# Gated cross-attention with a 2:4-sparse FFN on eight cores: the pass that finds the softmax maxima reads rounded keys in row groups, and its results are read four PSUM banks at a time

## The chip, the cores and the metric

The kernel runs on one Trainium2 chip with all 8 NeuronCores. Two cores share one of the four batch entries: one takes the even queries, the other the odd ones, 256 queries each, and each runs the whole layer for its queries. The metric is the device time of the slowest core in microseconds. The kernel before took 237.75 us, the median of three runs (235.25 to 238.95).

## The reference, cut to what matters

```
x = x + tanh(g_xattn) * mha(layernorm(x), ctx, ctx)      # 16 heads of 32, 512 queries, 1601 keys, causal mask
x = x + tanh(g_ffn) * ffn(layernorm(x))                  # silu(x Wg) * (x Wu), keep the two largest of four, Wd
mha: scores = q k^T / sqrt(32); masked keys get -10000; softmax; times v   (q: normalised x; k = v = ctx)
```

The softmax subtracts a maximum per query. Any value close to the true maximum gives the same quotient, so the pass that looks for it may be less exact than the scores that are exponentiated.

## The kernel before, in words

**Attention** goes over 8 pairs of heads (`u`), and inside a pair over 13 tiles of 128 keys (`kt`), two tiles in a step, so 7 steps (the last has one tile, of 65 keys). Scores are made with keys on the partitions: `score` (L910 in the profile) multiplies 97 rows of `k_stack` (rounded keys, rounded keys again, the rests of the rounding, and a row of ones) with 97 rows of `q_stack` (rounded queries, their rests, rounded queries again, and a row with minus the maximum). ScalarE takes the exponential (L590), and `values` (L932) multiplies with the values into `ps_o`. `hide` (L920) adds the mask.

**The maximum pass** runs one pair ahead. `score_max` (L885) makes the same scores with queries on the partitions, 96 rows deep, in 7 chunks a head and 14 a pair (512, 512, 322 masked for the first 128 queries; 512, 512, 322, 256 masked for the others). The chunks go round three PSUM banks `ps_max`. VectorE reads each chunk alone (`read_max`, L674 or, masked, L671), and TensorE's chunk number c waits for the read of chunk c-3. The 14 chunks of pair u+1 lie among the steps of pair u by the table `CHUNKS_AT`, some before and one behind the `values` of a step. From pair 1 on, those of pair u+2 begin already in the last step of pair u. At step 5 VectorE joins the parts (L683), `max_row` (L894) transposes them into `ps_m`, and ScalarE copies the row into `q_stack` (L550). That copy is the last thing the next pair waits for, so the starts of L550 mark the periods.

**Keys.** For the first 4 pairs the host gives the keys three times over (`k3`), so that a load (k_raw in the profile), a rounding on ScalarE (L544) and a subtraction on GpSimd (L325) fill `k_stack` directly. For the others `kT` is loaded once, rounded and split into `kT_hi` and `kT_lo` (L524, L436), and SyncE's queue copies them into `k_stack` by DMA, three copies a head. SyncE issues its DMAs in program order; a wait in front of one holds all behind it.

**Order** is written out by hand for every engine; nothing is scheduled by a planner. The **FFN** follows the last pair; its weights come through the ring `w_raw`.

## Time and profile before

| | us |
|---|---|
| profiled execution, its own time | 236.5 |
| span of its slowest core (core 3) | 234.5 |
| spans of all cores | 226.0 to 234.5 |
| TensorE, busy | 206.1 (88%) |
| VectorE, busy | 153.3 (65%) |
| ScalarE, busy | 115.4 (49%) |
| GpSimd, busy | 102.2 (44%) |

A row of the timeline gives start, duration, engine, line, output and inputs, and how many instructions were merged. The duration of a matmul holds its way through the array, so two in a row overlap: the distance from start to start says what one costs. "PEld" is the weight load that goes with each matmul. "idle before" names what released an engine that had waited.

### The profile page before, as it was taken

What the parts mean: (1) busy time and instruction counts of PE and PEld (TensorE: products, weight loads), DVE (VectorE), ACT (ScalarE), POOL (GpSimd) and SP (SyncE); (2) the same over time, 40 slices, a digit from 0 to 9 for tenths busy, and PEclk for the clock granted to TensorE, in tenths of its full rate; (3) what the DMA queues carried; (4) which work ended last, traced back from release to release, by engine and by line L of the source; (5) the groups of instructions that cost most, each with busy time, mean ns of one, the idle gap of its engine ahead of it and who ended that gap; (6) DMA issues with size and microseconds to landing.
All of it is one profiled execution on the core that took longest, in us unless ns stands there. A gap on an engine that the chain in (4) does not pass through costs nothing.

```text
span 234.5 us, 3757 instructions; the slowest of 8 cores (226.0 to 234.5 us)
## 1 busy us (share of the span) xinstructions
PE 206.1 (88%) x1389; PEld 148.7 (63%) x1389; DVE 153.3 (65%) x342; ACT 115.4 (49%) x228; POOL 102.2 (44%) x76
## 2 busy tenths in 40 slices
PE   6269799999999999799999996899945986999985
PEld 2144456566656566465656552899945976998865
DVE  2779983786656686347663227693597796797832
ACT  2264495959448564245576979313706507403110
POOL 9199594676001400000053532972973964950000
PEclk9958999999999999859999999799995897999999
DMA  6889797800997999940002331009974000000002
GB/s 146 211 233 333 162 243 156 272 12 0 188 219 204 297 325 255 239 139 0 0 3 56 126 113 67 0 13 307 367 229 163 1 0 3 0 0 3 0 0 89
DMA packets 7178, 30.34 MB, mean 129 GB/s; under 512 B 1388, under 2 KB 2796, under 8 KB 5624
## 3 DMA queue, kind: packets, MB, share of 16 engines
q1 hardware_dynamic: 6584, 29.58, 44.3%
q10 hardware_dynamic: 576, 0.53, 1.0%
q8 instruction: 11, 0.18, 0.3%
q14 instruction: 7, 0.06, 0.1%
HBM read 23.45 MB, written 0.52 MB: 102 GB/s over the span
## 4 chain that ended last, share of the span: by engine, by line
PE 41%; DVE 30%; DMA 12%; ACT 10%; issue 4%; POOL 1%; SPq 1%; ACTq 0%
PE ps_o L932 15%; PE ps_max L885 10%; PE ps_s L910 8%; DMA k_stack<-kT_lo 6%; ACT w_late_hi L568 4%; DVE w_late_lo L769 4%; DMA w_raw<-w_up 3%; DMA x_sb<-x 3%; DVE beats L779 2%; DVE beats L778 2%; DVE kept L797 2%; DVE beats L780 2%; DVE wins L783 2%; PE ps_o L1055 2%; DVE max_part L674 2%
## 5 line engine op out<-in xcount | busy, mean ns | idle before, releaser
L590 ACT ACTIVATE probs<-ps_s 128x512 f32<-128x512 f32 (+4 forms) x98 | 48.3, 531 | 36.5 <-PE ps_s L910 20.1
L674 DVE TENSOR_REDUCE max_part<-ps_max 128x1 f32<-128x512 f32 (+1 forms) x80 | 49.2, 646 | 24.3 <-PE ps_max L885 23.7
L932 PE MATMUL ps_o<-probs,v_ones 128*33 128x256 f32 (+4 forms) x416 | 50.0, 360 | 0.0
L885 PE MATMUL ps_max<-k_stack,q_stack 96*128 96x512 f32 (+2 forms) x112 | 46.5, 450 | 4.0 <-DVE q_stack L655 1.9
L429 POOL TENSOR_TENSOR w_early_lo<-w_raw,w_early_hi 128x512 fp32r<-128x512 f32 x16 | 21.6, 1366 | 54.9 <-ACT w_early_hi L568 54.9
L429 POOL TENSOR_TENSOR w_late_lo<-w_raw,w_late_hi 128x512 fp32r<-128x512 f32 x24 | 35.9, 1532 | 17.5 <-ACT w_late_hi L568 17.5
L325 POOL TENSOR_TENSOR k_stack<-k_raw,k_stack 32x512 fp32r<-32x512 f32 (+4 forms) x25 | 31.5, 1284 | 13.6 <-ACT k_stack L544 13.4
L910 PE MATMUL ps_s<-q_stack,k_stack 97*128 97x256 f32 (+1 forms) x196 | 33.8, 291 | 0.1
L885 PEld LDWEIGHTS ps_max<-k_stack,q_stack 96*128 96x128 f32 x112 | 21.5, 203 | 18.5 <-issue 6.0
L932 PEld LDWEIGHTS ps_o<-probs,v_ones 128*33 128x33 f32 (+1 forms) x416 | 19.8, 111 | 19.8 <-issue 5.9
L910 PEld LDWEIGHTS ps_s<-q_stack,k_stack 97*128 97x128 f32 (+1 forms) x196 | 28.7, 191 | 3.4 <-ACT probs L590 1.4
L671 DVE CUSTOM_DVE_ANT_0 hidden_out<-ps_max,consts_sb 128x322 f32<-128x322 f32 (+1 forms) x32 | 14.6, 455 | 9.0 <-PE ps_max L885 8.7
L544 ACT ACTIVATE k_stack<-k_raw 96x512 fp32r<-96x512 f32 (+4 forms) x25 | 15.3, 628 | 8.7 <-DMA k_raw<-k 8.7
L568 ACT ACTIVATE w_late_hi<-w_raw 128x512 fp32r<-128x512 f32 x32 | 17.1, 619 | 0.0
L631 ACT ACTIVATE kept_hi<-kept 128x1024 fp32r<-128x1024 f32 x3 | 3.2, 1060 | 28.3 <-DVE kept L797 28.3
L436 POOL TENSOR_TENSOR kT_lo<-kT_raw,kT_hi 128x1024 fp32r<-128x1024 f32 (+1 forms) x4 | 7.0, 1766 | 19.8 <-ACT kT_hi L524 19.8
L1038 PE MATMUL ps_max<-xT_hi,w_late_hi 128*128 128x256 f32 x32 | 10.1, 317 | 6.0 <-DVE silu L809 6.0
L1038 PE MATMUL ps_max<-xT_hi,w_early_hi 128*128 128x256 f32 x32 | 10.3, 324 | 5.6 <-DVE silu L809 3.1
L953 PE MATMUL ps_o<-warm 128*128 128x512 bf16 x33 | 12.9, 484 | 2.3 <-DVE ps_o L647 2.3
L568 ACT ACTIVATE w_early_hi<-w_raw 128x512 fp32r<-128x512 f32 x16 | 9.6, 636 | 7.5 <-DMA w_raw<-w_gate 7.3
L1055 PE MATMUL ps_o<-w_late_hi,kept_hi 128*128 128x512 f32 (+1 forms) x32 | 12.1, 379 | 0.9 <-DVE kept_lo L802 0.9
L1055 PE MATMUL ps_o<-w_late_hi,kept_lo 128*128 128x512 f32 (+1 forms) x32 | 12.0, 376 | 0.0
(125 smaller groups left out, 382.5 us busy)
## 6 DMA issues: line engine op xcount, KB each, us to landing
k_raw<-k SPq DMA_DIRECT2D x8, 600.8 KB, 9.4
w_raw<-w_gate SPq DMA_DIRECT2D x4, 1024.0 KB, 8.7
w_raw<-w_up SPq DMA_DIRECT2D x4, 1024.0 KB, 9.7
w_raw<-w_down SPq DMA_DIRECT2D x4, 1024.0 KB, 8.5
v_ones<-v SPq DMA_DIRECT2D x4, 858.0 KB, 17.5
k_stack<-kT_hi SPq DMA_DIRECT2D x16, 200.2 KB, 8.7
kT_raw<-kT SPq DMA_DIRECT2D x2, 801.0 KB, 7.9
k_stack<-kT_lo SPq DMA_DIRECT2D x8, 200.2 KB, 9.0
```

Of the source, the lines that this page charges most:

```text
L325: eng.tensor_tensor(lo, k3_raw[2 * HD:3 * HD, r % 2, hh, a:b], lo.bitcast(F32), ALU.subtract).then_inc(k3_lo_ready, 1)
L429: pool.tensor_tensor(lo[:, s], w_raw[:, q % RAW_RING, s], hi[:, s].bitcast(F32), ALU.subtract).then_inc(w_lo_ready, 1)
L544: act.activation(k_stack[0:3 * HD, 2 * r + hh, a:b], k3_raw[:, r % 2, hh, a:b], ACT.Copy).then_inc(k3_hi_ready, 1)
L568: act.activation(hi[:, s], w_raw[:, q % RAW_RING, s], ACT.Copy).then_inc(w_hi_ready, 1)
L590: act.activation(probs[0:K, e % P_RING, :, q0:SQ], score_bank(u, kt)[0:K, :].rearrange("p (h q) -> p h q", h=2)[:, :, q0:SQ], ACT.Exp, sca ...
L671: dve.tensor_tensor_reduce(hidden_out[:, 0:w], bank[:, 0:w], hidden[:, MASK_W - w:], 1.0, -3e38, ALU.add, ALU.max, part).then_inc(max_read, 1)
L674: dve.tensor_reduce(part, bank[:, 0:w], AX.X, ALU.max).then_inc(max_read, 1)
L885: pe.matmul(bank[:, 0:w], q_stack[0:3 * HD, 2 * u + hh, P * t:P * t + P], k_stack[0:3 * HD, slot(2 * u + hh), a:a + w], start=True, stop=T ...
L910: last = pe.matmul(bank[0:K, SQ * hh:SQ * hh + SQ], k_stack[:, slot(h), P * kt:P * kt + K], q_stack[:, h, :], start=hh == 0, stop=hh == 1 ...
L932: last = pe.matmul(ps_o[u % 2][64 * hh:64 * hh + VW, q0:SQ], v_ones[0:K, g % 2, kt, 2 * (u % 2) + hh, 0:VW], probs[0:K, e % P_RING, hh, q0 ...
L1038: last = pe.matmul(bank[n % 2][:, SQ * mm:SQ * mm + SQ], w[:, c, 2 * d + mm, :], xx[:, c, :], start=mm == 0 and c == 0 and k == 0, stop=mm ...
L1055: last = pe.matmul(bank[:, 0:b - a], x[:, j, m, P * t:P * t + P], w[:, m, a:b], start=j == first and m == 0 and k == 0, stop=j == JB - 1 a ...
```

## The change

The tripled keys are gone. All four groups of four heads load `kT` in two halves and are rounded and split, and all of `k_stack` is filled by DMA: 48 copies of 200 KB in place of 24. `kT_raw` lies in slots 2 and 3 of the weight ring. The first group's queries reach `q_stack` through 12 DMAs on ScalarE's queue.

The maximum pass multiplies rounded keys with rounded queries alone, 32 rows deep, the rows where the head lies in `kT_hi` and `qT_hi`, so that the two heads of a pair lie in different row groups of the array. It has four rounds a pair. A round writes up to four banks: two chunks for each head. VectorE reads a round with one `tensor_reduce` over 2 x 1024 elements (rounds 0 and 2), with two masked reads of 322 and one reduction over 2 x 322 (round 1), or with two masked reads of 256 (round 3). A round waits until all of the round before is read. Round r of pair u+1 stands in step r of pair u. The fourth bank comes from `ps_o`, which has one bank now.

```diff
-M_BANKS = 3
+M_BANKS = 4
-WARM_LOAD, WARM_Q, WARM_CHUNK, WARM_ROW, WARM_NORM = 14, 1, 1, 4, 18
+WARM_LOAD, WARM_X, WARM_Q, WARM_ROUND, WARM_ROW, WARM_NORM = 14, 6, 2, 3, 4, 18
...
-    CHUNKS_AT = [3, 2, 2, 2, 2, 0, 3]
...
+    ROUNDS = [[(0, 0, 512), (0, 512, 512)], [(0, 1024, MASK_W), (1, 1024, MASK_W)],
+              [(1, 0, 512), (1, 512, 512)], [(1, EDGE, TRI)]]
...
+    ROUND_AT = {0: 0, 1: 1, 2: 2, 3: 3}
...
+    SPLIT_K = {(0, 4): (1, 0), (0, 6): (1, 1), (1, 6): (2, 0), (1, 8): (2, 1), (3, 5): (3, 0), (3, 7): (3, 1)}
...
+            load_k(0)
+            sp.dma_start(v_ones[:, 0, 0:4, :, :], v[0][:, 0:4]).then_inc(v_first, 16)
+            for j in range(2):
+                fill_hi(0, j)
+            for j in range(2):
+                fill_lo(0, j)
...
+            load_k(2)
+            fill_stack(1)
+            load_k(3)
+            fill_stack(2)
+            load_v(2)
+            for q in range(RAW_RING):
+                load_w(q)
+            fill_stack(3)
...
+            for half in range(2):
+                round_k(0, half)
+            round_groups(0)
             act.wait_ge(gates_loaded, 32)
             act.activation(tanhs[:, :], gates[:, :], ACT.Tanh).then_inc(tanh_ready, 1)
+            fill_first(0)
             copy_row(0)
+            fill_first(1)
...
+            def read_round(u, r):
+                dve.wait_ge(max_scored, ROUND_ENDS[-1] * u + ROUND_ENDS[r])
+                heads = ps_rounds[:, :, :].rearrange("p (h i) w -> p h (i w)", h=2)
+                part = max_part[:, u % 2, :, :]
+                if r in (0, 2):
+                    last = dve.tensor_reduce(part[:, :, r], heads, AX.X, ALU.max)
                 else:
+                    w, c = (MASK_W, 1) if r == 1 else (TRI, 4)
+                    for hh in range(2):
+                        last = dve.tensor_tensor_reduce(hidden_out[:, hh, 0:w], heads[:, hh, 0:w], hidden[:, MASK_W - w:], 1.0,
+                                                        -3e38, ALU.add, ALU.max, part[:, hh, c:c + 1])
+                    if r == 1:
+                        last = dve.tensor_reduce(part[:, :, 3], heads[:, :, 512:512 + MASK_W], AX.X, ALU.max)
+                last.then_inc(max_read, 1)
...
+            def score_round(u, r):
+                g = u // 2
+                if u % 2 == 0:
+                    if r == 0:
+                        pe.wait_ge(qg_hi_ready, TURN_OF[g] + 1)
+                    pe.wait_ge(k_hi_ready, 2 * g + min(r, 1) + 1)
+                if len(ROUNDS) * u + r >= 1:
+                    pe.wait_ge(max_read, len(ROUNDS) * u + r)
+                for i, (t, a, w) in enumerate(ROUNDS[r]):
+                    for hh in range(2):
+                        d = HD * (2 * (u % 2) + hh)
+                        pe.matmul(ps_max[2 * hh + i][:, 0:w], qT_hi[d:d + HD, g, P * t:P * t + P],
+                                  kT_hi[d:d + HD, g % 2, a:a + w], start=True, stop=True).then_inc(max_scored, 1)
...
                     for kt in tiles:
                         if kt in HIDING:
                             hide(u, kt)
-                    chunks = CHUNKS_OF[u, step]
-                    for pair, i in chunks[:-1]:
-                        score_max(pair, i)
+                    if step in ROUND_AT and u + 1 < PAIRS:
+                        score_round(u + 1, ROUND_AT[step])
...
-                    for pair, i in chunks[-1:]:
-                        score_max(pair, i)
```

The order on TensorE in the steps 0 to 3 of one of the later pairs, before (L910 `score`, L885 maximum pass, L932 `values`, L946 the transposes of the finished heads):

```order
L885 MATMUL ps_max<-k_stack,q_stack 128x256
L932 MATMUL ps_o<-probs,v_ones 33x256 x4
L885 MATMUL ps_max<-k_stack,q_stack 128x512
L910 MATMUL ps_s<-q_stack,k_stack 128x256 x4
L885 MATMUL ps_max<-k_stack,q_stack 128x512
L932 MATMUL ps_o<-probs,v_ones 33x256 x4
L885 MATMUL ps_max<-k_stack,q_stack 128x322
L910 MATMUL ps_s<-q_stack,k_stack 128x256 x4
L885 MATMUL ps_max<-k_stack,q_stack 128x512
L946 MATMUL ps_m<-consts_sb,oT 128x97 x2
```

and in the same stretch of pair 1 now (L821 `score`, L792 the rounds, L845 `values`):

```order
L821 MATMUL ps_s<-q_stack,k_stack 128x256 x4
L792 MATMUL ps_max<-kT_hi,qT_hi 128x512 x4
L845 MATMUL ps_o<-probs,v_ones 33x33 x2
L821 MATMUL ps_s<-q_stack,k_stack 128x256 x4
L792 MATMUL ps_max<-kT_hi,qT_hi 128x322 x4
L845 MATMUL ps_o<-probs,v_ones 33x256 x4
L821 MATMUL ps_s<-q_stack,k_stack 128x256 x4
L792 MATMUL ps_max<-kT_hi,qT_hi 128x512 x4
L845 MATMUL ps_o<-probs,v_ones 33x256 x4
L821 MATMUL ps_s<-q_stack,k_stack 128x256 x4
L792 MATMUL ps_max<-kT_hi,qT_hi 128x256 x2
L859 MATMUL ps_m<-consts_sb,oT 128x97 x2
```

Single chunks, spread over both sides of `values`, have become blocks of four matmuls between `score` and `values`, and the steps from 4 on have none.

VectorE in the same pair now (L597 and L604 plain reductions, L601 masked reads, L621 to L628 the addition of a finished pair):

```order
L597 TENSOR_REDUCE max_part<-ps_max 128x2
L601 ISA hidden_out,max_part<-ps_max,consts_sb 128x322
L601 ISA max_part 128x1
L601 ISA hidden_out,max_part<-ps_max,consts_sb 128x322
L601 ISA max_part 128x1
L604 TENSOR_REDUCE max_part<-ps_max 128x2
L597 TENSOR_REDUCE max_part<-ps_max 128x2
L621 RECIPROCAL den_inv<-ps_m 128x4
L623 TENSOR_TENSOR att<-ps_m,den_inv 128x128
L628 SCALAR_TENSOR_TENSOR x_sb<-att,tanhs,x_sb 128x2x64
L601 ISA hidden_out,max_part<-ps_max,consts_sb 128x256
```

Ten plain reductions a pair have become three; the four masked reads have stayed. The addition of the finished pair stands in front of round 3 alone.

## Rows read from the trace of the kernel before

**Rows 1.** The page: busy us, share of the span and instructions of each engine.

```profile
PE   206.1 (88%) x1389; PEld 148.7 (63%) x1389; DVE 153.3 (65%) x342; ACT 115.4 (49%) x228; POOL 102.2 (44%) x76
```

**Rows 2.** A stretch: length, busy us of PE, PEld, DVE, ACT, POOL (instructions), clock, DMA.

```profile
95.50:114.00 18.50, 16.98 (x105) 10.57 (x105) 9.21 (x25) 7.25 (x15) 0.00 (x0) 0.82 0.37 97
```

**Rows 3.** Timeline of ScalarE: three of the eight copies that close a period.

```profile
25.06 0.59 ACT L550 ACTIVATE q_stack<-ps_m 1x512 fp32r<-1x512 f32 x1 [3.98 <-PE ps_m L894]
...
113.41 0.59 ACT L550 ACTIVATE q_stack<-ps_m 1x512 fp32r<-1x512 f32 x1 [0.64 <-PE ps_m L894]
...
127.03 0.59 ACT L550 ACTIVATE q_stack<-ps_m 1x512 fp32r<-1x512 f32 x1 [0.64 <-PE ps_m L894]
```

**Rows 4.** Timeline of TensorE; from 127.90 on there is no maximum pass.

```profile
63.51 0.63 PE L910 MATMUL ps_s<-q_stack,k_stack 97*128 97x256 f32 x4
63.99 0.26 PE L920 MATMUL ps_s<-band_b,ident_b 128*128 128x62 bf16 x2
...
126.61 0.38 PE L894 MATMUL ps_m<-ident_b,neg_max 128*1 128x128 bf16 x4
...
127.90 0.74 PE L910 MATMUL ps_s<-q_stack,k_stack 97*128 97x256 f32 x4
128.57 0.26 PE L932 MATMUL ps_o<-probs,v_ones 65*33 65x33 f32 x4
...
132.66 0.33 PE L946 MATMUL ps_m<-consts_sb,oT 97*128 97x97 f32 x2
132.92 1.06 PE L932 MATMUL ps_o<-probs,v_ones 128*33 128x256 f32 x8
133.90 0.74 PE L910 MATMUL ps_s<-q_stack,k_stack 97*128 97x256 f32 x4
...
137.41 0.45 PE L910 MATMUL ps_s<-q_stack,k_stack 97*65 97x256 f32 x2
```

**Rows 5.** Groups by line and form: VectorE's reads of the maximum pass.

```profile
L674 DVE TENSOR_REDUCE max_part<-ps_max 128x1 f32<-128x512 f32 x64 | 42.2, 687 | 23.9 <-PE ps_max L885 23.4
L671 DVE CUSTOM_DVE_ANT_0 hidden_out<-ps_max,consts_sb 128x322 f32<-128x322 f32 x16 | 7.8, 488 | 4.4 <-PE ps_max L885 4.4
L674 DVE TENSOR_REDUCE max_part<-ps_max 128x1 f32<-128x322 f32 x16 | 7.7, 481 | 0.4 <-PE ps_max L885 0.3
```

**Rows 6.** Timeline, all engines: hand-overs between TensorE and VectorE, and a merged pair.

```profile
24.26 0.23 DVE L683 TENSOR_REDUCE neg_max<-max_part 128x2 bf16<-128x6 f32 x2
24.61 0.23 PEld L894 LDWEIGHTS ps_m<-ident_b,neg_max 128*1 128x1 bf16 x4 [1.28 <-issue]
...
28.95 0.64 PE L885 MATMUL ps_max<-k_stack,q_stack 96*128 96x512 f32 x2
...
76.80 0.50 PE L885 MATMUL ps_max<-k_stack,q_stack 96*128 96x512 f32 x1
77.42 0.68 DVE L674 TENSOR_REDUCE max_part<-ps_max 128x1 f32<-128x512 f32 x1
```

**Rows 7.** The chain that ended last, in order of time: the one DMA of its middle.

```profile
81.75 15.23 DMA k_stack<-kT_lo
```

**Rows 8.** Timeline, all engines: the start, and a copy of finished heads.

```profile
1.66 0.45 ACTq L510 DMA_DIRECT2D gates<-g_xattn  x1
7.05 1.29 DVE L712 BATCH_NORM_STATS2 stats<-x_sb 128x6 f32<-128x512 f32 x2 [4.78 <-DMA x_sb<-x]
14.21 0.79 PE L885 MATMUL ps_max<-k_stack,q_stack 96*128 96x512 f32 x1 [1.91 <-DVE q_stack L655]
25.79 0.71 PE L910 MATMUL ps_s<-q_stack,k_stack 97*128 97x256 f32 x4
...
129.41 0.39 ACT L560 ACTIVATE oT<-ps_o 97x256 f32<-97x256 f32 x1
```

**Rows 9.** DMA issues by line: KB each, us from issue to landing.

```profile
gates<-g_ffn ACTq DMA_DIRECT2D x1, 0.5 KB, 17.0
```

**Rows 10.** The instructions of the tile `q_stack`: its twelve DMAs.

```profile
DMA to landing us min/median/max: 2.6/4.3/5.3
```

More of the change, by code:

```diff
@@ L80, in band @@
         return (i0, c0, w) if w > 0 else None
[L83 to L92 removed]
+    EDGE = 1024 + MASK_W
+    ROUNDS = [[(0, 0, 512), (0, 512, 512)], [(0, 1024, MASK_W), (1, 1024, MASK_W)],
+              [(1, 0, 512), (1, 512, 512)], [(1, EDGE, TRI)]]
+    assert QT == 2 and EDGE == SHIFT + 1 + TRI and EDGE + TRI == SHIFT + 1 + 2 * TRI
+    PARTS_OF = [range(0, 2), range(2, 5)]
+    ROUND_ENDS = [2 * sum(len(units) for units in ROUNDS[:r + 1]) for r in range(len(ROUNDS))]
     STEPS = [list(range(kt, min(kt + 2, KT))) for kt in range(0, KT, 2)]
@@ L539, in round_groups, with fill_first @@
                                ACT.Copy).then_inc(qg_hi_ready, 1)
-            def round_first(i):
-                r, hh, a, b = FIRST_PARTS[i]
-                act.wait_ge(k3_loaded[r % 2][hh], 16 * (r // 2 + 1))
-                act.activation(k_stack[0:3 * HD, 2 * r + hh, a:b], k3_raw[:, r % 2, hh, a:b], ACT.Copy
-                               ).then_inc(k3_hi_ready, 1)
+            def fill_first(r):
+                act.wait_ge(qg_lo_ready, 1)
+                for j in (2 * r, 2 * r + 1):
+                    for n, part in enumerate((qT_hi, qT_lo, qT_hi)):
+                        act.dma_start(q_stack[HD * n:HD * n + HD, j, :].bitcast(F32),
+                                      part[HD * j:HD * j + HD, 0, :].bitcast(F32)).then_inc(q_first[r], 16)
             def copy_row(u):
@@ L559, in copy_o @@
                     act.wait_ge(o_turned, u)
[L560 removed]
+                act.activation(oT[:, :], ps_o[0:64 + VW, 0:SQ], ACT.Copy).then_inc(o_copied, 1)
             def round_w(q, n):
@@ L645, in _ @@
             dve.memset(warm[:, :], 0.0)
-            for o in ps_o[::-1]:
-                last = dve.memset(o[:, :], 0.0)
-            last.then_inc(warm_set, 1)
-            def rest_q(i):
-                bank, h, many = FIRST_Q[i]
-                dve.wait_ge(q_hi_ready, i + 1)
-                lo = q_stack[HD:2 * HD, h:h + many, :]
-                dve.tensor_tensor(lo, bank[HD:2 * HD, 0:SQ * many].rearrange("p (h q) -> p h q", h=many),
-                                  lo.bitcast(F32), ALU.subtract).then_inc(q_lo_ready, 1)
+            dve.memset(ps_o[:, :], 0.0).then_inc(warm_set, 1)
             def rest_groups(n):
-                bank, g, many = QG_BANKS[n]
+                bank, g, many = Q_TURNS[n]
                 dve.wait_ge(qg_hi_ready, n + 1)
@@ L739, in _ @@
                         stats_of(u - 1)
-                    for pair, i in CHUNKS_OF[u, step]:
-                        read_max(pair, i)
+                    if step in ROUND_AT and u + 1 < PAIRS:
+                        read_round(u + 1, ROUND_AT[step])
                     if u == 0 and step in SPLIT_Q:
-                        for n in SPLIT_Q[step]:
-                            rest_groups(n)
+                        rest_groups(SPLIT_Q[step])
             add_attention(PAIRS - 1)
@@ L838, in _ @@
         def _(pe):
-            def turn_q(i):
-                bank, h, many = FIRST_Q[i]
-                for hh in range(many):
-                    for t in range(QT):
-                        src = xn3[:, t, h + hh, :, :].rearrange("p r d -> p (r d)")
-                        last = pe.transpose(bank[0:3 * HD, SQ * hh + P * t:SQ * hh + P * t + P], src, ident)
-                last.then_inc(q_turned, 1)
             def turn_groups(n):
-                bank, g0, many = QG_BANKS[n]
-                if n == 0:
-                    pe.wait_ge(xn_ready, QT)
+                bank, g0, many = Q_TURNS[n]
@@ L925, in values @@
                 pe.wait_ge(exp_done, e + 1)
-                if kt == 0:
+                if kt == 0 and u == 0:
+                    pe.wait_ge(v_first, 16)
+                elif kt == (4 if u == 0 else 0):
                     pe.wait_ge(v_loaded[g % 2], 16 * (g // 2 + 1))
-                    if u >= 2:
-                        pe.wait_ge(o_copied, u - 1)
+                if kt == 0 and u >= 1:
+                    pe.wait_ge(o_copied, u)
                 for hh in range(2):
-                    last = pe.matmul(ps_o[u % 2][64 * hh:64 * hh + VW, q0:SQ],
+                    last = pe.matmul(ps_o[64 * hh:64 * hh + VW, q0:SQ],
                                      v_ones[0:K, g % 2, kt, 2 * (u % 2) + hh, 0:VW],
```

307 lines of the change are left out of this document (99 added, 208 removed).

## The prediction

> **What bounds the kernel now.** I began with the busy shares of the page: TensorE is busy for 88% of the span, no other engine for more than 65% [rows 1]. That is an average over two stages, so I went on to the timeline. The copies that close a period split attention into pairs [rows 3]: row 0 ends the start at 25.06, row 7 stands at 127.03, so seven periods take 101.97 us. A regular one takes 127.03 - 113.41 = 13.62. The one before it is the odd one, 18.5 [rows 2]. There the chain shows a DMA into `k_stack` that landed 15.23 us after its issue [rows 7], and the granted clock averaged 0.82 over the stretch, against 1.00 in a regular period, so a part of it ran at the lower level, 1.2 GHz [rows 2]. It costs 18.5 - 13.6 = 4.9 us on this core, the slowest.
>
> Inside a regular period nothing waits on TensorE that matters; VectorE's gaps in front of its reads (23.4 us in total) are waits for TensorE [rows 5]. **TensorE sets the period, and VectorE follows one chunk behind, with three banks between them.** The last pair, which has no maximum pass, tells what TensorE needs without it [rows 4]: the scores of step 0 take 0.67 (127.90 to 128.57), the steps 4 and 5 take 3.51 (133.90 to 137.41), and from the row matmuls through step 6 to the next pair it is 1.29 (126.61 to 127.90).
>
> **The change, part by part.**
>
> *The new wait.* A round writes up to four banks and starts only when all of the round before is read. TensorE and VectorE no longer work on different banks of the pass; they take turns. From round r to round r+1 the time is the longer of two paths.
>
> The path over VectorE: the matmuls, the hand-over, the read, the hand-over back. The read of 2 x 1024: a chunk of 512 takes 687 ns and one of 322 takes 481 [rows 5], so (687 - 481) / 190 = 1.08 ns an element and 0.13 us fixed. 2048 elements give 2.2 + 0.13, and as the four fixed parts shrink to one and rows overlap a little I take 2.25 us. Hand-over to VectorE: a matmul that starts at 76.80 and lasts 0.50 is followed at 77.42, so 0.12; I take 0.1. Hand-over back: 24.26 + 0.23 to 24.61, 0.12 [rows 6].
>
> The matmuls of a round have no like in this trace. Two of 512 in a row take 0.64 together [rows 6]. If the two heads of a pair ran side by side, four would take that, 0.64. If nothing overlapped, four would take 0.64 + 2 x 0.23 = 1.1. I take 0.7, nearer to the lower end, since they use different rows of the array and different banks; 0.5 for the round of 322 (0.45 to 0.85 by the same reasoning).
>
> The Trainium skill ("TensorE: Matmul & The Clock Gate", Part 3) states that matmuls in different row groups start about 4 ns apart, and four of them of 512 columns run 3.07 times as fast. By that rule the sum would end some 3 us lower; no row here has such a pair.
>
> Rounds 0 and 2: 0.7 + 0.1 + 2.25 + 0.12 = 3.17 us. Round 1: two masked reads of 322 (488 ns, overlapping the next by a little, 0.45 each) and one plain read of 644, 0.13 + 0.70 = 0.83: 0.5 + 0.1 + 1.73 + 0.12 = 2.45. Together 8.79 us from the start of round 0 to the start of round 3.
>
> The path over TensorE: from round 0 to 1 its own work is the four small `values` and four scores, round 1.4 us with the round. From round 1 to 2, and 2 to 3, eight matmuls of `values` (132.92 to 133.90, 0.98) and the scores, 0.67: with the round about 2.2. **Each is shorter than the path over VectorE**, by 1.8, 0.2 and 1.0 us, so in steps 1 to 3 TensorE waits, with the `values` of the finished tiles behind it in its queue. The exponentials are no cover, they wait for the next scores.
>
> The period: scores of step 0 0.67, rounds 0 to 2 8.79, round 3 with `turn_o` 0.26 (132.66 to 132.92) and `values` 0.98 [rows 4], about 1.5, steps 4 and 5 3.51, rest 1.29. Sum 15.8 us, against 13.62. Bounds: 15.1 with matmuls side by side, each hand-over at 0.05 and reads of 2.17 (2048 elements at 1.06 ns), 17.0 with no matmuls side by side.
>
> *Extra changes of mode.* In a step there are now three kinds of matmul blocks instead of two. Four scores take 0.48 when another full-height matmul follows (63.51 to 63.99), and 0.67 when `values` follow [rows 4], so a change costs 0.19. I charge nothing for the third: in steps 1 to 3 it lies in the wait for VectorE. Without that cover it would be 4 x 0.19 = 0.8 us a period.
>
> The page "TensorEngine Tiling (Array Packing)" of the Trainium skill, Key Properties, says that a change of tiling mode drains TensorE; the 0.19 agrees with it.
>
> *VectorE's other work.* The addition of a finished pair stands before the read of round 3 only, and round 3 is needed at step 5, 5 us later: nothing. In pair 0 VectorE also splits the queries of the other groups (512 elements) in front of round 1: 0.7 us once.
>
> *One bank for `ps_o`.* `values` of a new pair wait for ScalarE's copy of the old (0.39 [rows 8]). In pairs 1 to 6 the wait for round 0 hides it. In pair 7 that cover is gone: 0.4 us once.
>
> *Keys.* The maximum pass no longer needs `k_stack`, only `kT_hi`, rounded one or two periods ahead. The stack for pair 6 is asked for about 30 us before `score` needs it instead of in the middle of period 4, so the wait of 4.9 us goes, with its lower clock. It is in the 101.97, so I don't take it off twice. Late next is the stack for pair 2: 12 query DMAs, a load and 12 stack DMAs stand in SyncE's queue from the third step of pair 0 on; 24 x 0.6 us of issue plus landing end near 50, and pair 2 starts at 24.8 + 2 x 15.8 = 56. GpSimd and ScalarE lose work that nobody waited for: nothing.
>
> *The start.* x lands as before (7.05), for it stands first in both queues. After the normalisation one turn and one rounding give `qT_hi`, and no rest is needed: round 0 starts near 12.0 instead of 14.21 [rows 8]. Four rounds take 8.8 + 1.3, so the parts are read at 22.1, and the row is copied by 23.1, two us sooner. But pair 0 needs its queries in `q_stack`, by DMAs that ScalarE issues behind its wait for the gates. These landed 17.0 us after an issue at 2.1 [rows 9], at 19.1; six issues of 0.45 [rows 8] and 2.6 to 4.3 to landing [rows 10] give 24.4 to 26.1. I take the first scores at 24.8 instead of 25.79: -1.0.
>
> *FFN.* Same work, other banks: nothing.
>
> **The sum**, against the profiled execution's own 236.5 us (span 234.5): periods 7 x 15.8 + 0.7 + 0.4 = 111.7 in place of 101.97, +9.7; start -1.0; result 245.2, so **245 us**. That execution lies 1.25 under the median of the runs, 237.75; within 2% of it is 233.0 to 242.5, about what a measurement of this kernel can tell from no change.
>
> **The rivals.**
>
> *Short turns, same time.* If the period is at its lower bound and the gates, and with them the queries, land early, a period is 15.1 and the start gains 2.5: 236.5 + 7 x 15.1 + 1.1 - 101.97 - 2.5 = 238.8, so 237 to 242. For it: the single hand-overs are few. Chance 0.22.
>
> *VectorE is no pacer, and the kernel gets faster.* Place: the read of a round. If one instruction over four banks read faster than one element a cycle, and 2048 took 1.4 us or less, the path over TensorE would decide. A period would be 10.8 (the last pair's steps plus the row) + 4 x 0.5 = 12.8, and the time 236.5 + 89.6 + 1.1 - 101.97 - 1.0 = 224. It decides for faster already where 2048 elements take 1.4 to 1.5 us. Against it: the slope of 1.08 ns between two widths. Chance 0.07.
>
> *Nothing side by side.* A period of 17.0: 245.2 + 7 x 1.2 = 253.6. For it: in all rows here matmuls follow one another, and each loads its own weights. Chance 0.13.
>
> *The clock.* TensorE would idle some 3 us of each period, in three pieces. After the one long wait the clock fell to a mean of 0.82 [rows 2]. If each period had that, its 8.9 us of own work would take 8.9 / 0.82, +1.9 a period, 258. Against it: no piece is longer than 1.8 us. Chance 0.06.
>
> **How the numbers follow.** The forecast, periods of 15.3 to 16.5 and 242 to 250 us, gets 0.52. Faster by over 2%: the pacer rival and a sliver of luck in the start, 0.08. Within 2%: the short turns and the low end of the forecast, 0.25. Slower: the rest of the forecast, nothing side by side, and the clock, 0.67. The range of 8 in 10 is 237 to 253: it takes in the short turns and nearly all of the serial case, and leaves out the faster case and the clock.
>
> **What the profile after would show.** Reductions over 2 x 1024 of about 2.25 us, two a pair, back to back with the rounds; idle time of TensorE in front of the rounds, released by VectorE's read, some 3 us a period; copies of the row 15.8 us apart, and none 18 apart; the first scores at about 24.8, released by a DMA into `q_stack`. I would be wrong if TensorE had no such waits, if the two heads' matmuls started 0.2 us apart rather than together (then the serial rival), or if pair 2 waited for its stack.

## The result and the profile after

The changed kernel takes **284.15 us** (median, 283.88 to 285.09) beside 238.35 for the kernel before on the same chip: a ratio of 1.202, 95% interval 1.186 to 1.219. Forecast were 245 and a range of 237 to 253. The sign was right, the size far off. (Where more than one round was run, ratios compare undisturbed executions alone, so below they can differ a little from the quotient of two medians.)

The page of the slowest core of after: busy us, share and instructions of each engine, then the span in 40 slices, TensorE's busy share and its granted clock in tenths.

```profile
PE 242.0 (86%) x1386; PEld 156.5 (55%) x1388; DVE 139.5 (49%) x279; ACT 105.4 (37%) x205; POOL 78.0 (28%) x55
...
PE   7766699799799799799799799986998199599966
...
PEclk9766656857757758658659559997999969999999
```

TensorE is busy for about as large a share as before [rows 1], yet for 36 us longer, with three instructions fewer. The digits say why: through attention most slices (7 us each) have a mean granted clock of 5 to 8 tenths. The same instructions took longer. The copies of the row, ScalarE's timeline on that core, give the periods:

```profile
25.12 0.59 ACT L493 ACTIVATE q_stack<-ps_m 1x512 fp32r<-1x512 f32 x1 [12.48 <-PE ps_m L801]
...
49.32 0.59 ACT L493 ACTIVATE q_stack<-ps_m 1x512 fp32r<-1x512 f32 x1 [0.65 <-PE ps_m L801]
69.93 0.59 ACT L493 ACTIVATE q_stack<-ps_m 1x512 fp32r<-1x512 f32 x1 [0.65 <-PE ps_m L801]
90.44 0.59 ACT L493 ACTIVATE q_stack<-ps_m 1x512 fp32r<-1x512 f32 x1 [0.65 <-PE ps_m L801]
...
172.38 0.59 ACT L493 ACTIVATE q_stack<-ps_m 1x512 fp32r<-1x512 f32 x1 [0.65 <-PE ps_m L801]
```

A period is 20.5 us for each of pairs 1 to 6, against 13.62 before [rows 3] and 15.8 forecast; period 0 is 24.2. From row 0 to row 7 it is 147.3 us against 101.97: 45.3 of the 47.5 us that this core lost. The other 2.1 lie behind row 7 (109.6 to the end, before 107.5), and row 0 itself is level (25.12, 25.06).

Inside one period, TensorE's timeline:

```profile
91.97 0.74 PE L792 MATMUL ps_max<-kT_hi,qT_hi 32*128 32x512 f32 x4
92.64 0.26 PE L845 MATMUL ps_o<-probs,v_ones 65*33 65x33 f32 x4
92.83 0.74 PE L821 MATMUL ps_s<-q_stack,k_stack 97*128 97x256 f32 x4
95.21 0.90 PE L792 MATMUL ps_max<-kT_hi,qT_hi 32*128 32x322 f32 x4 [1.64 <-DVE max_part L597]
96.04 1.92 PE L845 MATMUL ps_o<-probs,v_ones 128*33 128x256 f32 x8
97.89 1.22 PE L821 MATMUL ps_s<-q_stack,k_stack 97*128 97x256 f32 x4
99.05 1.22 PE L792 MATMUL ps_max<-kT_hi,qT_hi 32*128 32x512 f32 x4
100.19 1.92 PE L845 MATMUL ps_o<-probs,v_ones 128*33 128x256 f32 x8
```

and the granted clock in stretches of it (length; busy us and instructions of PE, PEld, DVE, ACT, POOL; clock; DMA share; GB/s):

```profile
93.00:94.00 1.00, 0.57 (x4) 0.36 (x4) 1.00 (x1) 0.96 (x3) 0.00 (x0) 1.00 0.00 0
94.00:95.00 1.00, 0.00 (x0) 0.00 (x0) 1.00 (x1) 0.46 (x1) 0.00 (x0) 0.81 0.00 0
...
95.00:108.00 13.00, 12.79 (x54) 6.59 (x56) 6.85 (x18) 4.27 (x8) 3.76 (x2) 0.50 0.00 0
...
109.00:110.00 1.00, 1.00 (x10) 0.71 (x11) 0.00 (x0) 0.34 (x2) 0.00 (x0) 1.00 0.72 164
```

One idle piece of 1.64 us stands in the period, the wait for the read of round 0. The clock falls inside it (a mean of 0.81 from 94 to 95), and behind it, it is 0.50, 1.2 GHz, for 13 us in which TensorE is busy without a gap; the same eight `values` take 1.85 us (96.04 to 97.89) instead of 0.98. Then it is back at full, and the next wait follows. **The waits forecast before rounds 2 and 3 don't appear**: at 1.2 GHz TensorE is the slower of the two. All waits of TensorE on VectorE's read in pairs 1 to 6, from the view of waits (total us, times, longest):

```profile
PE ps_max L792 <- DVE max_part L597: 9.6, 6, 1.7
```

Over all eight cores there are 48 such waits, six a core, of 1.55 to 1.66 us; 2.5 to 5 us behind their end the granted clock is 0.50 in 47 of them. The one left, on core 5, is an experiment that the chip made by itself. The period with it (first) and the next one:

```profile
48.82:65.18 16.36, 13.48 (x104) 7.72 (x104) 8.14 (x18) 8.71 (x18) 0.00 (x0) 1.00 0.96 233
65.18:85.70 20.52, 18.95 (x104) 10.17 (x105) 8.14 (x18) 7.23 (x15) 3.74 (x2) 0.67 0.84 203
```

With 104 matmuls in each, the period at full clock takes 16.4 us, with 2.9 us of idle time in it, near the forecast. It is that of pair 1, which took 14.6 us on core 5 of before, not 13.62. The other seven cores have the same period at a mean clock of 0.67, and there it takes 20.6 to 20.8. So in pair 1 the turn-taking costs 1.8 us and the clock 4.2 more.

### The profile page after: what moved, and what is told of

The parts are those of the page before. It is cut to its first block, busy times and chain, and to the rows that moved or that the text cites. A ratio compares the mean times of both kernels' runs of the same rounds, so it can differ in the third digit from the quotient of the medians.

```text
span 282.0 us, 3681 instructions; the slowest of 8 cores (275.8 to 282.0 us)
## 1 busy us (share of the span) xinstructions
PE 242.0 (86%) x1386; PEld 156.5 (55%) x1388; DVE 139.5 (49%) x279; ACT 105.4 (37%) x205; POOL 78.0 (28%) x55
## 4 chain that ended last, share of the span: by engine, by line
PE 54%; DVE 24%; ACT 9%; DMA 6%; issue 4%; ACTq 2%; DVEq 0%
PE ps_o L845 23%; PE ps_s L821 14%; PE ps_max L792 9%; DVE max_part L597 7%; ACT w_late_hi L511 5%; DMA w_raw<-w_up 3%; DMA consts_sb<-consts 3%; DVE w_late_lo L694 3%; DVE beats L704 2%; ACTq L487 2%; DVE beats L703 2%; DVE kept L722 2%; DVE beats L705 2%; DVE wins L708 1%; ACT mag L575 1%
## 5 line engine op out<-in xcount | busy, mean ns | idle before, releaser
L845 PE MATMUL ps_o<-probs,v_ones 128*33 128x256 f32 (+4 forms) x416 | 70.2, 471 | 0.4 <-ACT oT L503 0.4
L597 DVE TENSOR_REDUCE max_part<-ps_max 128x2 f32<-128x2048 f32 x16 | 36.7, 2293 | 65.9 <-PE ps_max L792 65.9
L821 PE MATMUL ps_s<-q_stack,k_stack 97*128 97x256 f32 (+1 forms) x196 | 47.5, 374 | 3.4 <-ACT probs L529 2.7
L821 PEld LDWEIGHTS ps_s<-q_stack,k_stack 97*128 97x128 f32 (+1 forms) x196 | 34.3, 243 | 27.5 <-issue 18.8
L845 PEld LDWEIGHTS ps_o<-probs,v_ones 128*33 128x33 f32 (+1 forms) x416 | 24.4, 136 | 30.4 <-issue 15.7
L792 PE MATMUL ps_max<-kT_hi,qT_hi 32*128 32x512 f32 (+2 forms) x112 | 27.4, 565 | 13.0 <-DVE max_part L597 12.5
L400 POOL TENSOR_TENSOR kT_lo<-w_raw,kT_hi 128x1024 fp32r<-128x1024 f32 (+1 forms) x8 | 15.0, 1883 | 81.3 <-ACT kT_hi L473 59.2
L792 PEld LDWEIGHTS ps_max<-kT_hi,qT_hi 32*128 32x128 f32 x112 | 12.8, 268 | 21.4 <-issue 14.4
L601 DVE CUSTOM_DVE_ANT_0 hidden_out<-ps_max,consts_sb 128x322 f32<-128x322 f32 (+1 forms) x32 | 13.4, 454 | 10.2 <-PE ps_max L792 10.2
L621 DVE RECIPROCAL den_inv<-ps_m 128x4 f32<-128x4 f32 x8 | 1.5, 182 | 25.6 <-PE ps_m L859 25.6
L511 ACT ACTIVATE w_early_hi<-w_raw 128x512 fp32r<-128x512 f32 x16 | 9.5, 628 | 10.2 <-DMA w_raw<-w_gate 8.7
L941 PEld LDWEIGHTS ps_max<-xT_hi,w_late_hi 128*128 128x128 f32 x32 | 7.2, 225 | 7.7 <-issue 6.7
L493 ACT ACTIVATE q_stack<-ps_m 1x512 fp32r<-1x512 f32 x8 | 4.7, 590 | 17.0 <-PE ps_m L801 17.0
```

The lines of the kernel that those rows point to most:

```text
L400: pool.tensor_tensor(kT_lo[:, a:b], kT_raw[:, g % 2, a:b], kT_hi[:, g % 2, a:b].bitcast(F32), ALU.subtract).then_inc(k_lo_ready, 1)
L511: act.activation(hi[:, s], w_raw[:, q % RAW_RING, s], ACT.Copy).then_inc(w_hi_ready, 1)
L597: last = dve.tensor_reduce(part[:, :, r], heads, AX.X, ALU.max)
L601: last = dve.tensor_tensor_reduce(hidden_out[:, hh, 0:w], heads[:, hh, 0:w], hidden[:, MASK_W - w:], 1.0, -3e38, ALU.add, ALU.max, part[:, ...
L792: pe.matmul(ps_max[2 * hh + i][:, 0:w], qT_hi[d:d + HD, g, P * t:P * t + P], kT_hi[d:d + HD, g % 2, a:a + w], start=True, stop=True).then_ ...
L821: last = pe.matmul(bank[0:K, SQ * hh:SQ * hh + SQ], k_stack[:, slot(h), P * kt:P * kt + K], q_stack[:, h, :], start=hh == 0, stop=hh == 1 ...
```

## The experiments

e1 to e4, e6 and e7 were executed once each. Two theories at first. **Theory W**: the wait of 1.6 us before round 1 drops the clock, and 13 us at 1.2 GHz follow. **Theory N**: the new matmuls of 32 rows do it, whatever waits there are.

### e1_short_read: the waits taken away

Rounds 0 and 2 are read over 256 of 1024 elements a head; the maximum is then over a part of the keys.

```diff
-                    last = dve.tensor_reduce(part[:, :, r], heads, AX.X, ALU.max)
+                    last = dve.tensor_reduce(part[:, :, r], heads[:, :, 0:256], AX.X, ALU.max)
```

> The changed kernel, but rounds 0 and 2 read 2 x 256 elements instead of 2 x 1024 (it leaves out most of the elements that the maximum is taken over). The matmuls, their order and their number stay; a read takes about 0.65 us instead of 2.29, so TensorE no longer waits for it. Theory W (the wait of 1.6 to 1.8 us in step 1 of each pair lowers the clock): the clock stays at 1.00 through pairs 1 to 6, the copies of the row stand 12.5 to 13.5 us apart instead of 20.5, the time is 225 to 235 us. Theory N (the 32-row matmuls themselves lower the clock or hold it low): the clock still averages near 0.65 there and the copies stand 17 to 20 us apart, 265 us or more. Theory D (my prediction's: only the read of a round is paid, the clock is a matter of its own): the copies come 3 us closer, 17.5.

Measured: 241.69 us beside 236.63 for before. Four periods of core 4 in one stretch, and its period 0:

```profile
77.09:130.55 53.46, 52.76 (x413) 30.61 (x414) 20.17 (x72) 32.52 (x66) 8.93 (x6) 1.00 0.53 159
25.00:49.00 24.00, 21.31 (x88) 11.55 (x88) 5.16 (x15) 8.43 (x16) 3.76 (x2) 0.52 0.65 156
```

Same matmuls, no waits, full clock, 13.4 us a period: W holds, and N falls as what makes the clock drop. (What the 32-row matmuls do once it has dropped is another question, see e8 and e9.) The time still missed its range, since period 0 stays at 22.4 to 27.3 us, at a mean clock of 0.56 to 0.70, for another reason (below). It also measures my path over TensorE: 13.4 us, not 12.8. The changes of mode that I charged at nothing are in it.

### e2_fill_wait: the wait left, but filled

Seven matmuls on the tile of zeros stand in TensorE's queue ahead of round 1.

```diff
+                    if step == 1 and 1 <= u < PAIRS - 1:
+                        keep_warm(ps_m, 7)
                     if step in ROUND_AT and u + 1 < PAIRS:
```

> The changed kernel with seven bf16 warm-up matmuls of 512 columns (1.5 us at 2.4 GHz) into the idle bank ps_m in front of round 1, in pairs 1 to 6: work without use in the place of the wait. Theory W: the clock stays at 1.00, the copies stand about 15.8 us apart, the sum of my prediction, and the time is about 250 us, for more work done. Theory N: the clock falls as before, the copies stand 20.5 us apart or, as the filling runs at 1.2 GHz too and takes 3 us, 21 to 22.

Measured: 255.34 us beside 236.63. TensorE's timeline on core 6, and its five periods from 65.61 to 144.58:

```profile
98.81 0.73 PE L792 MATMUL ps_max<-kT_hi,qT_hi 32*128 32x512 f32 x4
...
100.24 1.69 PE L866 MATMUL ps_m<-warm 128*128 128x512 bf16 x7
101.95 0.56 PE L792 MATMUL ps_max<-kT_hi,qT_hi 32*128 32x322 f32 x4
```

```profile
65.61:144.58 78.97, 74.04 (x551) 41.34 (x552) 42.12 (x90) 39.82 (x81) 12.60 (x8) 1.00 0.53 148
```

Round 1 starts 3.14 us after round 0, about as late as in after (3.24), so the turn-taking is untouched; it is only that TensorE works meanwhile. The clock stays at 1.00 and a period is 78.97 / 5 = **15.8 us**, the period of the forecast. Seven useless matmuls a pair save 29 us, though the time lies 5 us above the 250 expected. Of the 6.9 us that a period lost, 2.2 are turn-taking and 4.7 are the clock.

### e3_before_wait: the same wait in the kernel before

Four reads of 2 x 512 elements that nobody uses stand in VectorE's queue at the start of pairs 1 to 6.

```diff
+                    if step == 0 and 1 <= u < PAIRS - 1:
+                        for _ in range(4):
+                            dve.tensor_reduce(idle_out[:, u, _, :], x_sb[:, :, :], AX.X, ALU.max)
```

> The kernel before with four reads of 1024 elements of x_sb (about 1.1 us each, results unused) on VectorE at the start of pairs 1 to 6, so that the reads of the maximum pass come 4.4 us late and TensorE, three banks ahead, has to wait once a period for some 2 us. No 32-row matmul in it. Theory W: the clock falls once a period and the copies stand 19 to 22 us apart instead of 13.6, 275 to 290 us. Theory N: the clock stays at 1.00 and the copies stand 15 to 16 us apart, about 250 us.

Measured: 269.13 us. On core 5, the wait, and a period with its clock:

```profile
85.28 0.58 PE L889 MATMUL ps_max<-k_stack,q_stack 96*128 96x256 f32 x1 [3.80 <-DVE max_part L675]
```

```profile
77.70:97.97 20.27, 16.47 (x104) 9.72 (x105) 13.38 (x29) 8.64 (x17) 3.21 (x2) 0.83 0.72 237
```

The time lies 6 us under W's range, but far above the 250 of N: a wait of 3.8 us costs a kernel without any 32-row matmul 6.7 us a period (20.3 for 13.62), and its mean clock falls to 0.83. As 3.8 of the 6.7 are the wait itself, some 2.9 are the clock, less than the 4.7 of after: here each low stretch (time at 1.2 GHz without a break) lasts 6.8 us, there 13.7.

### e4_two_banks: the pass in units of one chunk, two pairs of banks

The seven units of a pair (one chunk of both heads) alternate between two pairs of banks, and a unit waits only for the one two before it. The reads are then of 2 x 512, and the units stand in steps 0 to 4.

```diff
-                    pe.wait_ge(max_read, len(ROUNDS) * u + r)
+                if c >= 2:
+                    pe.wait_ge(max_read, c - 1)
...
+    UNITS_AT = {0: ([0], [1]), 1: ([], [2]), 2: ([3], [4]), 3: ([5], []), 4: ([], [6])}
```

> The changed kernel with its keys and 32-row matmuls, but the unit of the maximum pass is one chunk for both heads, two banks; two units alternate, and unit c waits for the read of unit c-2. The seven units of a pair are spread over steps 0 to 4 (two, one, two, one, one), on both sides of the values. VectorE reads 2 x 512 at once. If the loss comes from the four-bank turn taking (with the clock behind it), it goes: the clock stays at 1.00, the copies stand 12.5 to 13.5 us apart, and the time is 232 to 240 us, with the longer start kept. If the 32-row matmuls are at fault, the copies stay near 17 to 20 us apart.

Measured: 248.87 us, missed. Where the clock is full, a period is 13.63 us (core 7: rows at 96.80, 110.42, 124.05 and 137.68), level with before and not the 12.8 to 13 hoped for; and period 0 takes 15.8 to 29.7 us. On core 7, between the row and the first scores:

```profile
18.80 1.04 PE L864 MATMUL ps_o<-warm 128*128 128x512 bf16 x4
27.39 1.19 PE L819 MATMUL ps_s<-q_stack,k_stack 97*128 97x256 f32 x4 [7.56 <-DMA q_stack<-qT_hi]
```

That leaves two questions: what eats the saving of the row groups, and what delays the start.

### e7_full_height: the same units over 128 rows

Keys and queries of all four heads of a group go into one matmul; its result is the sum over them, so only the time is looked at.

```diff
-                    pe.matmul(..., qT_hi[d:d + HD, g, P * t:P * t + P], kT_hi[d:d + HD, g % 2, a:a + w], ...)
+                    pe.matmul(..., qT_hi[:, g, P * t:P * t + P], kT_hi[:, g % 2, a:a + w], ...)
```

> Two banks at a time, old start, but each matmul of the maximum pass takes all 128 rows of kT_hi and qT_hi instead of the 32 of its head (so it forms the sum over four heads, and both heads get the same maximum). The columns and the reads stay. Theory M (what the row groups save in columns they lose by changes of the array's mode, 0.19 us each in front of and behind a block): four scores that a unit follows take 0.48 us again instead of 0.66, a unit of two 512 takes some 0.6 before the next full-height block, and the period stays within 0.4 us of 13.63. Without theory M, losing the side-by-side pairs costs all of the columns, 2948 / 2.4 GHz = 1.2 us a period: 14.9.

Measured: 238.85 us beside 237.94, and 13.50 us a period at full clock (core 0: rows at 96.41, 109.91 and 123.42). Two rows of e4 (core 7), and two of e7 (core 0):

```profile
99.37 0.73 PE L819 MATMUL ps_s<-q_stack,k_stack 97*128 97x256 f32 x4
100.04 1.06 PE L843 MATMUL ps_o<-probs,v_ones 128*33 128x256 f32 x8
```

```profile
103.56 0.64 PE L819 MATMUL ps_s<-q_stack,k_stack 97*128 97x256 f32 x4
104.03 0.64 PE L790 MATMUL ps_max<-kT_hi,qT_hi 128*128 128x512 f32 x2
```

Four scores take 0.67 where `values` follow them and 0.47 ahead of a full-height unit. In e4, `98.33 ... x2` to 98.76 is 0.43 for two 512-column matmuls of 32 rows; in e7, 102.98 to 103.56 is 0.58 for two of 128. What a unit gains by its row groups, the array's changes of form around it take back, and 0.13 us a period more. That is not why the whole lies 10 us below e4 (248.87): period 0 takes 17.6 to 21.0 us here at a mean clock of 0.82 to 0.91, against 23.3 to 29.7 at 0.55 to 0.63 on seven cores of e4.

### e5_two_banks_start and e6_after_start: queries first

SyncE waits until the first queries are in `q_stack` before it issues the bulk loads, and itself issues the queries of pair 1. e5 is e4 with that, e6 is after with it.

```diff
+            sp.wait_ge(q_first[0], 16 * STACK_DMAS)
             sp.dma_start(v_ones[:, 0, 4:, :, :], v[0][:, 4:]).then_inc(v_loaded[0], 16)
             load_k(1)
```

> Two banks at a time, with another order of the start: SyncE waits until the first pair's queries have landed in q_stack before it issues the rest of the values, the keys of group 1 and the stack of heads 2 and 3, and the six query DMAs of the second pair move from ScalarE's queue to SyncE's. Theory Q (the small query DMAs of 32 KB land 8 us late because bulk transfers share the DMA engines, TensorE idles 7 us in front of the first scores, and the clock falls for the whole of pair 0): the first scores come at 20 to 25 instead of 27.4, the first two copies of the row are 15 to 17 us apart instead of 20 to 30, and the time is 234 to 240 us, 9 to 12 below that with the old start. Against it: if the DMAs of 32 KB are slow by themselves (issue and descriptors), the first scores stay at 26 to 28 and the time near 248.

> The changed kernel with the same new start. Theory Q: pair 0 loses some 5 us, 278 to 281 us in place of 284; the pairs 1 to 6 keep their wait, their low clock and their 20.5 us. Against it: 283 to 285.

Measured: e5 243.93 us (240.25 to 249.04) beside 237.94, e6 284.09. The queries do land sooner: in e5 the first scores start at 19.6 to 28.5 us and period 0 takes 14.3 to 17.6. But on seven of the eight cores period 1 or 2 pays it back, and both times miss what was expected. On core 5 of e5, the longest wait of ScalarE for the keys of the next group (total, times, longest):

```profile
ACT kT_hi L478 <- DMA w_raw<-kT: 11.1, 4, 6.0
```

In e6 the slowest core gained nothing: all its later periods stay at 20.5. Two things on other cores of e6 bear on W. On core 2, in one period of 15.72 us, the clock stayed at 1.00 behind a wait of 1.56 us; its later ones, with the same wait, take 20.5 to 20.8. And in pair 0 the wait before round 1 is 1.42 to 1.44 us on seven cores: the clock fell on four of them and stayed on three.

### e8 to e11: the transfers behind it

e8 is e5 with the keys of group 1 rounded later (tiles 6 and 8 of pair 0), those of groups 2 and 3 in pairs 2 and 3. e9 is e8 over 128 rows.

```diff
-        SPLIT_K = {(0, 4): (1, 0), (0, 6): (1, 1), (1, 6): (2, 0), (1, 8): (2, 1), (3, 5): (3, 0), (3, 7): (3, 1)}
+        SPLIT_K = {(0, 6): (1, 0), (0, 8): (1, 1), (2, 5): (2, 0), (2, 7): (2, 1), (3, 8): (3, 0), (3, 10): (3, 1)}
```

> Two banks at a time with the new start, and ScalarE rounds the later keys later: group 1 at tiles 6 and 8 of pair 0, group 2 at tiles 5 and 7 of pair 2 instead of 6 and 8 of pair 1, group 3 at tiles 8 and 10 of pair 3. In the version before it, ScalarE stood up to 6 us in front of the rounding of a half group whose load had not landed, with the exponentials behind it, TensorE idled, and the clock fell for 10 to 20 us on most cores. Theory K (that wait and the clock behind it is all that keeps this version from 13.6 us a pair): no copy of the row is more than 16 us from the last on any core, and the time is 227 to 234 us, faster than before by 2 to 4%. Against it, if the early traffic is simply too much for the DMA engines and only another wait takes over (the stack of pair 2 or the values): 236 to 244.

> The same with all 128 rows in the maximum pass (the maximum is that of the sum over four heads). Theory M (the changes of mode eat what the row groups save): periods of 13.5 instead of 13.6, the time within 2 us of the 32-row version in the same call. Without theory M it would be 7 to 9 us slower than that.

Measured: e8 243.74 us beside 238.91, ratio 1.024 (1.016 to 1.032), missed; e9 238.51, ratio 1.001 (0.996 to 1.007). Periods 0 and 1 are now right (core 0 of e8: 15.85 and 13.64), and pair 2 is late on every core. SyncE's queue and TensorE on core 0 of e8:

```profile
32.60 0.73 SPq L333 DMA_DIRECT2D q_stack<-qT_hi  x1
...
40.50 1.08 SPq L298 DMA_DIRECT2D w_raw<-kT  x2
41.62 1.20 SPq L310 DMA_DIRECT2D k_stack<-kT_hi  x2
```

```profile
52.34 0.83 PE L823 MATMUL ps_s<-q_stack,k_stack 97*128 97x256 f32 x4 [3.04 <-issue]
```

Twelve query transfers of 0.6 us of issue each stand ahead of the first stack transfer for pair 2. After 3.04 us of idle time the clock is 0.50 again and the period is 24.1.

e8 and e9 differ in the rows of the maximum pass alone. In pair 2, core 2 of e8, its wait and 20 us behind it:

```profile
52.97 1.19 PE L823 MATMUL ps_s<-q_stack,k_stack 97*128 97x256 f32 x4 [4.83 <-issue]
...
54.00:74.00 20.00, 20.00 (x83) 10.25 (x84) 9.29 (x20) 7.71 (x15) 3.78 (x2) 0.50 0.50 123
```

and core 3 of e9:

```profile
53.35 1.20 PE L823 MATMUL ps_s<-q_stack,k_stack 97*128 97x256 f32 x4 [5.82 <-issue]
...
59.00:70.00 11.00, 11.00 (x87) 7.21 (x85) 6.52 (x18) 6.57 (x13) 3.80 (x2) 1.00 0.54 127
```

In e8 the clock is at 0.50 from 51.5 to 75.4, in e9, behind a longer wait, from 51.7 to 58.5. It is so in all runs. Counting the low stretches that begin between the first scores and row 7, the eight kernels with 32-row matmuls have 132, and 127 of them last 10.2 to 27.3 us; the six whose maximum pass has 96 or 128 rows have 70, and 69 of them last 3.4 to 6.8 us. **So theory N was half right: the wait makes the clock fall, but with 32-row matmuls in the work behind it, it stays low for longer.** What in those matmuls or in the changes of form around them does it is not shown.

e10 reorders that queue (own queries and stack of pair 2 first, keys of group 2 behind), e11 is e10 over 128 rows.

```diff
-            fill_queries()
-            load_k(2)
-            fill_stack(1)
+            for heads in ((0, 1), (2, 3)):
+                fill_queries(heads)
+                for j in heads:
+                    fill_hi(1, j)
+                    fill_lo(1, j)
+            load_k(2)
```

> e8_late_keys with one thing changed, the order in which SyncE issues transfers in the first two pairs: for pair 2 first its own query and stack transfers (6 and 6), then those of pair 3, and the keys of group 2 behind them; before, 12 query transfers and two key loads stood ahead of the first stack transfer. In e8_late_keys core 0 pair 2's stack transfers were issued at 41.6 to 47.2 us, its scores started at 52.3, and rows 2 to 3 took 20 to 29.5 us, partly at half the clock. Theory O (this queue alone makes pair 2 late): the stack of pair 2 is issued by 40, its scores start within 1 us of pair 1's last, rows 2 to 3 take 13.6 to 15 us on most cores, no other pair gets longer, and the time falls by 5 to 12 us to 231 to 239 (e8_late_keys had 243.7 beside 238.9 for the kernel before). Theory D (the transfers are late because all sixteen engines and the start as a whole are late, the order only says who waits): pair 3 or pair 4 takes the wait instead, and the time stays at 241 to 246.

> e10_pair_two_first with the matmuls of the maximum over all 128 rows (the sum over four heads; its time alone is looked at). Theory M, as in e7_full_height: one change of the array's form less on each side of a unit, 13.5 us a pair against 13.64 where the clock is full, that is 0.9 us in six pairs, so 1 to 5 us below e10_pair_two_first (e9_late_keys_full stood 5.2 below its twin), and if theory O holds 228 to 236 us, level with or below the kernel before. Against it: if the 5.2 us of e9 was only how far the clock fell in pair 2, the two kernels here lie within 1.5 us of each other once pair 2 no longer waits.

Measured: e10 240.97 us (235.59 to 243.29) beside 238.74, ratio 0.994 (0.987 to 1.001); e11 **233.38 us** (231.89 to 244.89), ratio 0.977 (0.970 to 0.984). Theory O holds in part. Pair 2 starts in time, but the next wait is there at once: ScalarE on core 4 of e10 and of e11.

```profile
55.81 1.06 ACT L481 ACTIVATE kT_hi<-w_raw 128x1024 fp32r<-128x1024 f32 x1 [3.04 <-DMA w_raw<-kT]
```

```profile
57.01 1.06 ACT L481 ACTIVATE kT_hi<-w_raw 128x1024 fp32r<-128x1024 f32 x1 [3.95 <-DMA w_raw<-kT]
```

The keys of group 2, now last in the queue, come late; ScalarE waits for them with the exponentials behind it in its queue, and TensorE waits for those. What then happens to the clock differs. TensorE on the same two cores:

```profile
57.41 0.99 PE L826 MATMUL ps_s<-q_stack,k_stack 97*128 97x256 f32 x4 [1.36 <-ACT probs L536]
```

```profile
59.91:62.41 2.50, 2.50 (x14) 1.53 (x14) 1.01 (x6) 0.66 (x2) 0.87 (x1) 0.50 0.79 172
```

```profile
58.60 0.99 PE L826 MATMUL ps_s<-q_stack,k_stack 97*128 97x256 f32 x4 [2.38 <-ACT probs L536]
```

```profile
61.10:63.60 2.50, 2.50 (x26) 1.52 (x26) 1.01 (x6) 1.25 (x3) 0.87 (x1) 1.00 0.79 169
```

The first two are e10: 1.36 us of idle time, then 0.50. The last two are e11: 2.38 us, and the clock stays at 1.00. The length of an idle piece alone doesn't decide. By the two ratios the kernels lie 1.7% apart, about 4 us, and only 0.8 of that are the six periods at 0.14 (13.64 and 13.50). The low stretches go the same way: 6.8 to 27.3 us on six cores of e10, 3.4 on six cores of e11.

### e12_padded_queries: all of the computation over 128 rows

The queries of each head stand in a tile of their own, with zeros in the other heads' rows, so that a 128-row matmul gives that head's scores alone.

```diff
+        q_wide = att_sb("q_wide", [P, 2, HG, SQ], F32R)
...
+                for j in heads:
+                    last = dve.tensor_copy(q_wide[HD * j:HD * j + HD, g % 2, j, :],
+                                           qT_hi[HD * j:HD * j + HD, g, :].bitcast(F32))
...
+                    pe.matmul(..., q_wide[:, g % 2, 2 * (u % 2) + hh, P * t:P * t + P], kT_hi[:, g % 2, a:a + w], ...)
```

> e11_pair_two_first_full (233.4 us beside 238.7 for the kernel before) computing the whole of what is asked: its matmuls of the maximum ran over all 128 rows of keys and queries and so summed four heads; here the queries of each head stand in a tile of their own (128 x 4 x 256 for each of two groups in turn) with zeros in the rows of the other three, so that the sum over 128 rows is that head's scores. VectorE fills it: one memset at the start, where it waits for x anyway, two 32 x 256 copies before the first round and fourteen more (two behind the first row, four each behind the joins of the periods 0, 1 and 3), none of which it had a wait shorter than 2.9 us for in e11. Theory M (a matmul of 128 rows beside full-height ones costs the array no change of form, whatever the rows hold): periods of 13.5 us where the clock is full, the start 0.5 to 1 us later, 232 to 236 us in all, below the kernel before by 1 to 3%. Against it: the copies of VectorE come between the reads and give the waits of TensorE back, and periods are 13.6 or more; or the start moves the transfers of pairs 1 to 3 against each other again as in e5 and e8, and the time is 237 to 242.

Measured: 234.71 us (233.88 to 236.39) beside 238.31 (233.47 to 242.37), ratio 0.998 (0.993 to 1.003). The period is the 13.5 us of theory M (core 4: rows at 94.77, 108.27 and 121.77). By the ratio it is level with the kernel before; the medians lie 3.6 us apart, since 11 of before's 17 executions lie above 238, so I claim no gain.

## Why the prediction was right in its sign and wrong in its size

- **The turn-taking: right.** The read of 2 x 1024 was put at 2.25 us and took 2.29 (16 of them, mean 2293 ns). Four 512-column matmuls of two heads take 0.67 us (91.97 to 92.64), as taken, not the 1.1 of the serial rival. The period that follows was put at 15.8 and is 15.8 in e2, 15.72 in the one later period of e6 that kept its clock, and 16.4 in that of after, pair 1. The three waits in that last one are 1.66, 0.18 and 0.82 us, forecast were 1.8, 0.2 and 1.0. The two heads' matmuls do start together (91.97), and the next two 0.34 us later.
- **The clock: the step that failed.** The sum let a wait cost only its own length, and the rival in which it costs more got a chance of 0.06, "against it: no piece is longer than 1.8 us". One piece of 1.6 us was enough, 47 times in 48, and the price was not the +1.9 a period that I gave it (a mean of 0.82 over 8.9 us of work) but +4.7 (e2 against after). The 8.9 has no row behind it: a period of 15.8 less 3 us of waits is 12.8 us of work, for which the same mean gives +2.8 and 265, still short. The six periods, 4.2 in pair 1 and 4.7 in the others, are 28 of the 39 us between 245 and 284. Part of that price belongs to the change's own 32-row matmuls, of which the prediction had no word in this place: a low stretch lasts 13.7 us in after and 6.8 in e3, where the clock costs 2.9 a period, so a rough estimate of their part is 4.7 - 2.9 = 1.8. The evidence stood in the trace of before. The stretch of [rows 2] was read as a wait of 4.9 us, but on core 3 TensorE's idle piece in it is

```profile
97.02 0.73 PE L885 MATMUL ps_max<-k_stack,q_stack 96*128 96x512 f32 x2 [1.75 <-DMA k_stack<-kT_lo]
```

and the clock behind it

```profile
95.27:97.02 1.75, 0.00 (x1) 0.00 (x0) 0.00 (x0) 0.44 (x2) 0.00 (x0) 1.00 1.03 234
...
98.00:104.00 6.00, 6.00 (x33) 3.99 (x27) 3.52 (x9) 2.56 (x5) 0.00 (x0) 0.50 0.73 202
```

  A piece of 1.75 us, then nearly 7 us at 1.2 GHz (97.94 to 104.77), half of which, 3.4 us, is most of the 4.9 that the period lost. The piece was no longer than those I had just forecast once a period, and I took the length of the whole delay for the length of the idle time. The Trainium skill ("TensorE: Matmul & The Clock Gate", Part 1, "A second HAM failure mode") tells of a kernel that cycles through PSUM banks, idles briefly between groups of matmuls, and swings between the two levels; after is such a case, with 1.6 us once in 20.5.
- **The cover of the mode changes: right for the forecast, left out of a rival.** I charged nothing for them, "without that cover it would be 0.8 us a period". With the waits the period came out as summed. Where they are gone (e1) the path over TensorE is 13.4 us, 0.6 more than the 12.8 of the rival without a pacer, which had no term for it.
- **The start: wrong twice, with a small net.** The gates were forecast at 19.1; the first query transfer was issued already at 13.04. Row 0 was put at 23.1 and came at 25.12, for the rounds of the start run at the lower clock too (four 512-column matmuls 1.15 us, 18.91 to 20.06), round 1 behind an idle piece of 1.84. The first scores start at 27.43, not 24.8. Then ScalarE, which issues the other six query transfers, does nothing else; its queue and the TensorE rows that wait for its exponentials:

```profile
25.68 2.48 ACTq L487 DMA_DIRECT2D q_stack<-qT_lo  x1
28.19 1.87 ACTq L487 DMA_DIRECT2D q_stack<-qT_hi  x2
...
30.73 0.61 ACTq L487 DMA_DIRECT2D q_stack<-qT_hi  x1
...
32.04 1.28 PE L821 MATMUL ps_s<-q_stack,k_stack 97*128 97x256 f32 x4 [2.66 <-ACT probs L529]
```

  The sum had six issues by 0.45 us ahead of the first scores and none behind; here single ones take up to 2.48. Period 0 got 8 us longer than the 16.5 forecast, in part by the clock again (a mean of 0.63 from 25 to 50 us).
- **The stack for pair 2: right, and hidden.** Forecast at 50, needed at 56. In after, pair 2 starts at 69.9, so nothing waits. In e8, where the start is 20 us faster, it is the next wait, as named.
- **FFN, the single bank for `ps_o`: small.** Row 7 to the end is 2.1 us longer; 0.4 of it was forecast, and what the rest is was not looked into.

## What to carry to other kernels

A wait on TensorE has two prices: its own length, and what the lower clock makes of the work behind it. The second can depend on that work: here it was dearer with matmuls of 32 rows in it. Take the second from the trace, by the idle piece in TensorE's own timeline and the granted clock in the microseconds after it, before calling a wait cheap. Two smaller buffers that alternate beat one big read (248.87 against 284.15, e4), and where a wait can't be avoided, matmuls that nobody needs can pay: 29 us here. When a transfer queue is made faster at one place, look at what stands behind it (e5, e8 and e10 each uncovered the next wait).
